# Gathers of a fused embedding, attention and routed FFN kernel issued four steps ahead on GpSimd, with its sums and copies in front of them

### What is the reference?

```python
item_emb, fourier, visit = emb_table[ids], geo_table[ids], visit_table[ids]
cat = concat(gelu(item_emb @ w_item + b), gelu(fourier @ w_geo + b), gelu(visit @ w_visit + b))
fused = layer_norm(gelu(cat @ w_fuse + b_fuse)) * gamma + beta      # norm 1
h  = item_emb + 0.1 * fused * (ids != 0)
h1 = h + attention(layernorm(h))             # norm 2, 4 heads of 16, 128 tokens each, projection
x  = layernorm(h1)                           # norm 3
weights = x @ wr + br                        # a token is chosen if its weight is among the best 63 of its 128
y  = (gelu(x @ w1 + b1) @ w2 + b2) * weights # added for the chosen tokens only
out = h1 + x + where(chosen, y, 0)
```

### Which lines change?

`fetch` in step i now gets group i+4 instead of i+3 and stands behind the power of norm 1. `weighted`, `add_x3`, the visit copy and `base` stand in front of that power; the gathers that the copy needs were issued one step earlier. `u` has two buffers, so that `base` of a group no longer waits for the row sum of the group just before it, but of the one two before. At the start GpSimd issues the gathers of groups 0, 1 and 2 with `base(0)` between the last two; VectorE takes over the zero fills and the visit copies of groups 0 and 1, and writes the gather indices one step earlier. In the two first steps (`filling`) the order of GpSimd differs, as the code shows.

```diff
-        u = sb("u", [P, GB, D])
-        u0 = sb("u0", [P, GB, D])
+        u = [sb(f"u{p}", [P, GB, D]) for p in range(2)]
+        u_base = sb("u_base", [P, GB, D])
...
             def base(g, par):
-                wait(pool, "h1_ready", 1, g - 1, alone=True)
+                wait(pool, "h1_ready", 1, g - 2, alone=True)
+                wait(pool, "u_ready", 1, g - 1, alone=True)
...
             fetch(0, 0)
-            pool.memset(minus_half[:, :], -0.5)
...
-            visit(0, 0, 0)
+            fetch(1, 1)
             pool.wait_ge(consts_ready, 1)
+            pool.wait_ge(zeros_ready, 3)
+            pool.wait_ge(gathered[0], 64)
             base(0, 0)
+            fetch(2, 0)
...
             def step(i, odd, half):
-                a, d, nxt = i + 2, i - 2, i + 3
+                a, d, nxt, far = i + 2, i - 2, i + 3, i + 4
                 if on(d):
                     rstd(ve3, rs3, "ve3_ready", "rs3_ready", d)
-                if on(nxt):
-                    fetch(nxt, 1 - odd)
-                if on(a):
-                    rstd(ve1, rs1, "ve1_ready", "rs1_ready", a)
-                if on(nxt):
-                    visit(nxt, 1 - odd, half + 1 + odd)
                 if on(d):
                     weighted(d)
                 if on(d):
                     add_x3(d)
-                if on(nxt):
+                if on(nxt) and not (filling(i) and i == -2):
+                    visit(nxt, 1 - odd, half + 1 + odd)
+                if on(nxt) and not filling(i):
                     base(nxt, 1 - odd)
                 if on(a):
+                    rstd(ve1, rs1, "ve1_ready", "rs1_ready", a)
+                if on(far) and not filling(i):
+                    fetch(far, odd)
+                if on(nxt) and filling(i):
+                    base(nxt, 1 - odd)
+                if on(a):
                     rstd(ve2, rs2, "ve2_ready", "rs2_ready", a)
+                if type(i) is int and i == -2:
+                    fetch(3, 1)
...
         def _(dve):
+            dve.memset(minus_half[:, :], -0.5)
...
+            last.then_inc(zeros_ready, 1)
             dve.wait_ge(ids_in, 16)
...
+            for p in range(2):
+                dve.wait_ge(gathered[p], 64)
+                wait(dve, "vt_ready", 1, p - 1)
+                dve.tensor_copy(gv[:, :, :], G[p][:, 0:GB, 2 * D:FEAT]).then_inc(S["gv_ready"], 1)
...
-                if on(i + 3):
-                    next_indices(i + 3, odd)
+                if on(i + 4):
+                    if filling(i):
+                        dve.wait_ge(gathered[odd], 64)
+                    next_indices(i + 4, 1 - odd)
```

More of the change, by code:

```diff
@@ L239, in filling @@
             return type(i) is int and i < 0
+        def filling(i):
+            return type(i) is int and i < 0
         def ffn_bank(d):
@@ L323, in base @@
             def base(g, par):
-                wait(pool, "h1_ready", 1, g - 1, alone=True)
+                wait(pool, "h1_ready", 1, g - 2, alone=True)
+                wait(pool, "u_ready", 1, g - 1, alone=True)
                 pool.tensor_tensor(
-                    u0[:, :, :], of(valid, g).unsqueeze(2).to_broadcast([P, GB, D]),
+                    u_base[:, :, :], of(valid, g).unsqueeze(2).to_broadcast([P, GB, D]),
                     b_tenth[:, :].unsqueeze(1).to_broadcast([P, GB, D]), ALU.mult
@@ L330, in base @@
                 wait(pool, "u0_ready", 1, g, alone=True)
-                pool.tensor_tensor(u[:, :, :], u0[:, :, :], G[par][:, :, 0:D], ALU.add
+                pool.tensor_tensor(u[par][:, :, :], u_base[:, :, :], G[par][:, :, 0:D], ALU.add
                                    ).then_inc(S["u_ready"], 1)
@@ L398, in step @@
                     rstd(ve2, rs2, "ve2_ready", "rs2_ready", a)
-            pipeline(pool, step, ahead=3)
+                if type(i) is int and i == -2:
+                    fetch(3, 1)
+            pipeline(pool, step, ahead=4)
             rstd(ve3, rs3, "ve3_ready", "rs3_ready", NG - 4)
@@ L612, in _ @@
         def _(dve):
+            dve.memset(minus_half[:, :], -0.5)
+            dve.memset(neg_max[:, :], 0.0)
+            dve.memset(o[:, :, :], 0.0).then_inc(zeros_ready, 1)
+            dve.wait_ge(zeros_ready, 1)
+            dve.memset(o[:, :, D:D + 1], 1.0).then_inc(zeros_ready, 1)
+            for p in range(2):
+                dve.memset(V[p][:, :, :, HD + 1:VC], 0.0)
+                last = dve.memset(V[p][:, :, :, HD:HD + 1], 1.0)
+            last.then_inc(zeros_ready, 1)
             dve.wait_ge(ids_in, 16)
@@ L620, in _ @@
             dve.wait_ge(ids_ready, 2)
-            dve.tensor_copy(idx[0][:, :], of(idx_all, 0)).then_inc(S["idx_ready"], 1)
+            for p in range(2):
+                dve.tensor_copy(idx[p][:, :], of(idx_all, p)).then_inc(S["idx_ready"], 1)
             dve.memset(ones[:, :], 1.0)
@@ L845, in norm1, with rows @@
                 scale(s1, t1, rm1, "s1_ready")
-            def rows(a):
+            def rows(a, odd):
                 wait(dve, "s1_ready", 1, a)
-                dve.tensor_tensor(of(R, a), s1[:, :, :], u[:, :, :], ALU.add
+                dve.tensor_tensor(of(R, a), s1[:, :, :], u[odd][:, :, :], ALU.add
                                   ).then_inc(S["h1_ready"], 1)
@@ L905, in step @@
                 if on(a):
-                    rows(a)
+                    rows(a, odd)
                 if on(e):
@@ L931, in step @@
                     route(d)
-            pipeline(dve, step, ahead=3)
+            pipeline(dve, step, ahead=4)
             take_weights(0)
```

### Where does the old version spend its time?

The page is one execution under the profiler, slowest core; times in us unless marked ns, Lnnn a source line. Parts: engine busy times, 40 slices in busy tenths (PEclk is TensorE's granted clock), DMA queues, the critical chain, the costliest instruction groups (busy, mean ns, idle before and its releaser), DMA issues. The chain is left out here.

```text
span 559.2 us, 16259 instructions
## 1 busy us (share of the span) xinstructions
PE 475.2 (85%) x5658; PEld 370.2 (66%) x5658; DVE 412.2 (74%) x1656; ACT 371.9 (67%) x662; POOL 345.8 (62%) x412
## 2 busy tenths in 40 slices
PE   5768899898989999998989999999989998977660
PEld 2446677776777767776777777777777776755450
DVE  1367888787777777778777776877777688778487
ACT  1245778777777777776877776876876678847450
POOL 5756676666766667566676656665765676441583
PEclk9899999999999999899999997997999899989855
DMA  3222111211211121011111121111111111000046
GB/s 102 30 26 34 26 22 18 20 19 23 23 23 23 23 23 21 12 16 20 23 23 23 23 23 18 16 16 18 23 23 23 23 20 19 8 2 4 20 131 151
DMA packets 23732, 15.80 MB, mean 28 GB/s; under 512 B 18848, under 2 KB 21536, under 8 KB 23584
## 3 DMA queue, kind: packets, MB, share of 16 engines
q0 software_dynamic: 6144, 9.97, 14.0%
q1 hardware_dynamic: 17568, 5.58, 3.7%
HBM read 11.08 MB, written 4.19 MB: 27 GB/s over the span
## 5 line engine op out<-in xcount | busy, mean ns | idle before, releaser
L312 POOL DMA_INDIRECT G<-table,idx x128 | 125.9, 984 | 96.8 <-issue 86.0
L320 POOL TENSOR_TENSOR rs<-ve,minus_half 128x4 f32<-128x4 f32 x96 | 98.1, 1031 | 38.5 <-DVE ve L660 33.6
L763 DVE TENSOR_REDUCE neg_max<-psum 128x4 f32<-128x512 f32 x128 | 84.7, 684 | 20.7 <-PE psum L1117 20.6
L456 ACT ACTIVATE hid<-psum,wt 128x512 f32<-128x512 f32 x64 | 40.4, 682 | 46.3 <-remote 38.0
L1045 PE MATMUL psum<-wt,hid 128*128 128x64 f32 x512 | 67.9, 289 | 1.5 <-ACT hid L456 1.4
L449 ACT ACTIVATE prob<-psum 128x512 f32<-128x512 f32 x128 | 66.1, 603 | 3.6 <-PE psum L1087 2.3
L1045 PEld LDWEIGHTS psum<-wt,hid 128*128 128x128 f32 x512 | 63.9, 203 | 2.5 <-ACT hid L456 2.4
L1087 PE MATMUL psum<-q_s,k_s 32*128 32x128 f32 x1024 | 48.1, 286 | 17.9 <-issue 11.7
L1087 PEld LDWEIGHTS psum<-q_s,k_s 32*128 32x128 f32 x1024 | 39.2, 185 | 32.9 <-issue 26.0
L1117 PE MATMUL psum<-k_s,q_s 32*128 32x128 f32 x1024 | 40.9, 300 | 14.7 <-ACT prob L449 14.7
L1117 PEld LDWEIGHTS psum<-k_s,q_s 32*128 32x128 f32 x1024 | 34.9, 202 | 22.4 <-issue 14.2
(11 more groups left out here) (118 smaller groups left out, 1108.2 us busy)
## 6 DMA issues: line engine op xcount, KB each, us to landing
out<-R SPq DMA_DIRECT2D x13, 256.0 KB, 2.6
G<-table,idx POOLq DMA_INDIRECT x128
wt<-packed SPq DMA_DIRECT2D x1, 1028.0 KB, 4.9
q_s<-max_t SPq DMA_DIRECT2D x32, 8.0 KB
out<-R SPq DMA_DIRECT2D x1, 512.0 KB, 3.9
out<-R SPq DMA_DIRECT2D x2, 128.0 KB, 2.9
ids_sb<-ids SPq DMA_DIRECT2D x1, 64.0 KB, 1.9
```

The costliest lines, as they stand in the source:

```text
L312: pool.indirect_dma_start(G[par][:, b, :], None, table, bass.IndirectOffsetOnAxis(ap=idx[par][:, b:b + 1], axis=0),).then_inc(gathered[par ...
L320: pool.tensor_tensor(rs[:, :], ve[:, :], minus_half[:, :], ALU.pow).then_inc(S[dst], 1)
L456: act.activation(by_row(hid[:, m, :]), two_banks((ffn_bank(d), ffn_bank(d) + 1), m), ACT.Gelu_apprx_tanh, bias=w["b_1"][:, m:m + 1]).then_ ...
L763: dve.tensor_reduce(neg_max[:, GB * h:GB * h + GB], bank[h].rearrange("p (b k) -> p b k", b=GB), AX, ALU.max, negate=True).then_inc(S["max ...
```

### How fast was the old version?

| what | value |
|---|---|
| median of three runs (lowest to highest) | 563.73 us (563.06 to 573.81) |
| profiled execution, its span | 561.32 us, 559.2 us |
| busy: TensorE, VectorE, ScalarE, GpSimd | 475.2, 412.2, 371.9, 345.8 us |
| mean granted TensorE clock | 0.946 of full speed |
| gathers: 128 instructions, 984 ns each | 125.9 us busy on GpSimd |
| the first gather of two following steps starts at | 265.03 us and 280.42 us |
| copies of the visit features on GpSimd wait for gathers | 44.0 us in total, 31 times |

### What was expected?

TensorE was taken to bound the steady steps, busy 72.51 of 80 us. A gain of 1 to 2 us at the start and about as little from the steady steps gave 562 us, between 554 and 567.

### Did it help?

Slower: a run takes 12.3% more time than it did.

The changed kernel takes 631.49 us (median of ten runs, 628.28 to 636.8) against 564.36 us, a ratio of 1.1226 with a 95% interval of 1.1183 to 1.1269: 12% slower. The profiled execution has a span of 633.9 us instead of 559.2 us, and the mean granted clock fell from 0.946 to 0.865.

The account below looks back on a forecast made before the run.

Parts of the forecast that it names:

- counts only where TensorE waits for it, directly or through VectorE: Steady steps: the change acts on GpSimd, busy 52.09 of 80 us, and matters only where TensorE waits for GpSimd.
- Gathers from 271.21 us at the earliest, ended between 276.0 and 278.0: Steady step: gathers start after norm 1's power and take 4.81 us; powers of norms 2 and 3 end between 278.4 and 280.0.
- half a microsecond absorbed: Steady step: VectorE scales at 279.5, TensorE transposes 1.0 us after that start; a delay up to 0.5 us is absorbed.
- was off the path: Whole span: TensorE waited for gathers only four times, 5.1 us together, so the visit copy's wait for gathers did not count.
- A gain of 1 to 2 us at the start: Start: first power some 2 us later behind group 2's gathers, but most of TensorE's 5.1 us of gather waits goes.
- The way I named as the strongest to a slower kernel: Gathers stretch 1 us beside VectorE's work, norm 2 late, TensorE loses some 0.4 us in each of 26 steps: about 574 us.

### Why was the prediction wrong?

**The main cause.** Four gathers that GpSimd issues back to back hold TensorE's results up, from the second or third gather until about 1 us behind the last one (0.8 to 0.9 us in the loop steps of the changed kernel, 0.85 to 1.2 us in the kernel before). The change moved this run of gathers from behind the power of norm 3 to behind the power of norm 1, where it meets the second feed-forward product, the transposes and the scores. There it costs more. The changed kernel without the loop's gathers takes 13.7 us for a step; the kernel before, with them in the old place, takes 15.7 us, and the changed one 18.2 us. With only the order of GpSimd's step put back, and all else of the change kept, the kernel took 580.41 us beside 576.87 us of the kernel before, a ratio of 1.009 instead of 1.123. With the four gathers spread over the step, one at a time with other GpSimd work between them, the hold was gone (552.37 us beside 564.38, one run).

**What the 2.5 us of a step are.** ScalarE's wait for results that TensorE's records show as done grew from 38.0 us in 20 waits (1.9 us each) to 79.5 us in 25 waits (3.2 us each): 1.3 us. And TensorE lost its clock: 18 windows of 17.75 us, between 129 and 449 us, all have a mean granted clock of 0.81 to 0.90, while in the kernel before 14 of 18 windows of a step's length have 0.99 or 1.00. Windows of half a microsecond of the changed kernel (length, TensorE, its loads, VectorE, ScalarE, GpSimd busy; then granted clock):

```profile
300.00:300.50 0.50, 0.34 (x2) 0.20 (x2) 0.00 (x0) 0.00 (x0) 0.50 (x1) 1.00 0.66 75
300.50:301.00 0.50, 0.14 (x4) 0.10 (x3) 0.00 (x0) 0.00 (x0) 0.40 (x1) 1.00 0.28 40
...
302.50:303.00 0.50, 0.50 (x1) 0.37 (x2) 0.50 (x2) 0.50 (x1) 0.50 (x2) 0.50 0.14 16
...
305.50:306.00 0.50, 0.50 (x28) 0.50 (x20) 0.50 (x2) 0.31 (x1) 0.10 (x1) 1.00 0.00 0
```

TensorE is busy for 0.34 and 0.14 us of two half microseconds, and soon after it runs at the lower of its two levels, 1.2 GHz, until about 305.2 us. The product of the item and geo features takes 2.08 us in that stretch and 1.12 us at full clock, that of the visit features 1.06 and 0.61 us: 1.4 us together. The two make 2.7 us against the 2.5 us measured; this is an estimate, as the second part is read from one step.

**GpSimd "counts only where TensorE waits for it, directly or through VectorE."** This step failed, and the rest hung on it. I took semaphores for the only way from GpSimd to TensorE. With 128 rows of 32 B instead of 608 B in each gather, the wait stayed at 3.4 us and the time at 1.119 of the kernel before; with as many bytes for each group loaded by SyncE at the same place of the step, from fixed rows of the table, and no gathers issued by GpSimd in the loop, the kernel took 522.73 us beside 564.38. So neither the bytes nor the place alone holds TensorE, but GpSimd's issue of gathers. In that run GpSimd also had its 4.8 us per step free. Its powers there wait for VectorE's variances (175.6 us in 61 waits), so this is hardly where the time came from.

**Gathers from 271.21 us at the earliest, ended between 276.0 and 278.0, half a microsecond absorbed.** The chain of power and gathers was sized rightly: in one step of the changed kernel the gathers began 0.17 us behind the power and ended 4.96 us after their start, at 300.90, against 4.81 us. The two powers behind them were late, at 301.74 us, because VectorE, itself held up, gave the variances late. "How late are the powers" was the wrong question.

**The wait for gathers "was off the path".** True, and of no use: TensorE's waits that the profile puts down to gathers were 5.1 us in the whole span, while a loop step of the kernel before took 1.9 us more than one without gathers. That cost stood in the profile under another name, ScalarE's 38.0 us of "remote" waits in front of the feed-forward's activation, 20 times, each ending 0.85 to 1.2 us behind a run of gathers (one ran to 269.84 us, and ScalarE went on at 270.73). VectorE worked on in that wait, from 269.40 to 270.76 us with hardly a pause, on operands that were there already: what comes late is TensorE's new results. I passed over it.

**A gain of 1 to 2 us at the start.** It became a loss of 9.3 us up to the fourth copy of the maxima; 3.7 us of that are there at the first one, at 43.49 us instead of 39.82. The first power comes at 22.76 us instead of 19.36, 3.4 us late where I had said 2: the gathers of group 2 need indices that VectorE writes only behind its copy of group 1's visit features, and that copy waited 5.44 us for its gathers. The remaining 5.6 us fall in the next three steps, where gathers already stand in the new place.

**The way I named as the strongest to a slower kernel,** gathers that stretch beside VectorE, did not happen: a gather took 1004 ns on average instead of 984 ns.

**What stays open.** Which path the gathers and TensorE share, and whether the number of gathers or that of their rows counts: every gather of these runs had 128 rows. The Trainium skill, page "SBUF — State Buffer", section "SBUF: two separate sides", has a port pair that only GpSimd and VectorE share, and says of the others: "PE, ACT, and DVE's dedicated pair never wait on anyone." By that rule it would not be this port. No run here shows which one it is. In one step of the changed kernel TensorE's records go on for 52 loads and matmuls behind the second feed-forward product, whose result is late, and only then break into pieces. The Trainium skill, page "TensorE: Matmul & The Clock Gate", gives in its opening table TensorE's queue a depth of 64. A TensorE that stood still while its queue filled would fit that depth, but it is argued, not shown. Why ScalarE's wait is longer at the new place (3.2 instead of 1.9 us) was not separated from the work that it meets there.

### What carries over to other kernels?

Gathers issued by GpSimd were not free for TensorE here, though it hardly waited for them (5.1 us in the kernel before): look for idle time of ScalarE and VectorE in front of TensorE's results that ends about 1 us behind the last gather. A run of gathers can be moved to another place of the step, which made 1.9 or 4.5 us of a step here, or broken up: with other GpSimd work between them the same four gathers left TensorE alone, and the kernel took 552.37 us beside 564.38, one run each. Before anything is moved, a run without it shows what it costs where it stands.

### What did the hardware show that was not expected?

- Gathers from GpSimd held up TensorE's results: back to back they added 1.9 us (an estimate) to a 13.7 us step in one place and 4.5 us in another. In a step each, the end of the hold followed the last gather by 0.82, 0.89 and 0.95 us in the changed kernel, the kernel before and the one with rows of 32 B.
- The hold did not shrink with the bytes: 20 GB/s and 1 GB/s in the steady window give waits of at most 3.3 and 3.4 us.
- With pauses between the gathers (2.3 to 3.1 us from start to start instead of 1.25 to 1.4) ScalarE followed TensorE's transposes by 0.03 us and the granted clock stayed at 1.00 in the loop, in the one run of this kind.
